# Decoder layer: two of sixteen feed-forward chunks computed query-major and turned, two norms halved, new orders of work

## What was changed

Chunks 1 and 3 are no longer made by `up`. For each query tile t an item `wide.t.0` multiplies with `xTH`/`xTL` of the tile as the stationary side and the weights of both chunks moving (2 x 128 columns, 12 matmuls of 256 columns); ScalarE copies the 128 x 256 result to SBUF (`copy.t.0`), and `up.1` and `up.3` become two float32 transposes each. The norm of tile 0 of the first layer and of tile 1 of the third is done in two halves of 256 columns, each with its transposes and copies; `project_wide` waits for both halves of its tile, `project_x` for the second only at its third k. The lists of all engines are written anew; the number of `warm` items stays 29.

```
+BESIDE = ((1, 3),)
+HALVED = {(0, 0), (2, 1)}
 PE_WORDS, start:
-xT.0.1 warm.14 warm.28 warm.12 xT.0.0 warm.18 xT.0.3 Q.0 xT.0.2 Q.1 K.0 K.1
+xT.0.1 xT.0.0.0 xT.0.0.1 warm x6 Q.2 xT.0.2 xT.0.3 Q.0 K.0 Q.1
 PE_WORDS, between the second and the third layer:
-Wo.1.1.0 Wo.1.1.1 Wo.1.1.2 sum.1.1 Wo.1.1.3 warm x7 xT.2.0 warm.13 warm.22 xT.2.1 warm.23 warm.27
-up.0 up.1 up.2 down.0 up.3 up.4 down.1 down.2 down.3 up.5 up.6 down.4
+Wo.1.1.1 sum.1.1 Wo.1.1.2 Wo.1.1.3 xT.2.0 warm x3 wide.0.0 xT.2.1.0 warm.21 xT.2.1.1 wide.1.0
+up.0 up.1 up.2 up.3 down.0 down.1 up.4 up.5 up.6 down.2 down.3 up.7 up.8
 ACT_WORDS, there:
-keep.1.1 high.xT.2.0 high.xT.2.1 gelu.0 gelu.1
+high.xT.2.0 keep.1.1 high.xT.2.1.0 high.xT.2.1.1 copy.0.0 copy.1.0 loadH.24 gelu.0 gelu.1
 DVE_WORDS, there:
-mv.6 norm.6 stats.7 mv.7 norm.7 low.xT.2.0 low.xT.2.1 hh.0 hl.0 loadH.23 loadH.24
+norm.6 stats.7 mv.7 low.xT.2.0 norm.7.0 norm.7.1 low.xT.2.1.0 low.xT.2.1.1 loadH.23 hh.0 hl.0
 SP_WORDS, start:
-x.1 x.3 x.0 x.2 dma.0 dma.4 dma.1 bias.1 dma.3
+x.1 x.0 dma.2 x.3 x.2 dma.0 dma.4 dma.1 dma.3
...
+            def project_wide(t, p):
+                name = "wide", t, p
+                take_banks(name)
+                places = sorted(place_of(("F", c)) for c in BESIDE[p])
+                step = places[1] - places[0]
+
+                def both(level, k):
+                    return W[:, places[0]:places[1] + 1:step, level, k * P:(k + 1) * P]
+
+                for c in BESIDE[p]:
+                    wait_low(pe, ("F", c))
+                pe.wait_ge(g_high, max(HIGHS["high", *part] for part in parts(2, t)))
+                dst, own = G(name)[:, 0:2 * P].rearrange("p (c n) -> p c n", c=2), slice(t * P, (t + 1) * P)
+                for k in range(KT):
+                    nc.tensor.matmul(dst, xTH[:, k, own], both(0, k), start=k == 0, stop=False)
+                    nc.tensor.matmul(dst, xTH[:, k, own], both(1, k), start=False, stop=False)
+                pe.wait_ge(g_done, max(DONE["low", *part] for part in parts(2, t)))
+                for k in range(KT):
+                    mm = nc.tensor.matmul(dst, xTL[:, k, own], both(0, k), start=False, stop=k == KT - 1)
+                mm.then_inc(g_full, 1)
+
+            def turn_wide(i):
+                p, c = beside(i)
+                pe.wait_ge(a_done, max(COPIES["copy", t, p] for t in range(QT)))
+                for t in range(QT):
+                    mm = nc.tensor.transpose(PS[:, UP_BANKS[i % 3], t * P:(t + 1) * P], aside(t, p)[:, c * P:(c + 1) * P], ident[:, :])
+                mm.then_inc(h_full, 1)
...
+            def copy_wide(t, p):
+                act.wait_ge(g_full, FULL["wide", t, p])
+                wait_weighed(act, *weighed_by(UNITS - 2, 0))
+                nc.scalar.activation(aside(t, p), G(("wide", t, p))[:, 0:2 * P], ACT.Copy).then_inc(a_done, 1)
...
-            def normed(i):
+            def normed(i, h=None):
...
+                nc.vector.tensor_scalar(xn(i)[:, columns_of(h)], x_in[:, t, columns_of(h)], mv[:, i, 0:1], rstd[:, i:i + 1], ALU.subtract, ALU.mult).then_inc(xn_dve, 1)
```

More of the change, by code:

```diff
@@ L102 @@
 PE_WORDS = words("""
[L103 to L114, removed]
@@ L115 @@
-    down.11 down.12 up.15 down.13 down.14 down.15
+    warm.27@3 warm.7@3 warm.2@3 xT.0.1@5 xT.0.0.0@0 xT.0.0.1@6 warm.9@7 warm.1@1 warm.5@1 warm.23@4 warm.24@0 warm.19@4 Q.2@3 xT.0.2@0 xT.0.3@2 Q.0@1
+    K.0@7 Q.1@4 M.0.1@5136 K.1@2 M.0.0@7605 K.2@1 V.0@7 M.1.1@2430 V.2@6 Q.3@0 turn.0@1 S.0.0@2345 V.1@1 v2.3@2 M.1.0@7065 S.0.1@1234 K.3@5 M.2.0@1407
+    V.3@2 turn.1@3 M.2.1@1607 S.1.0@2345 AV.0.0@6 AV.0.1 P.0 AV.0.2 S.1.1@0123 AV.0.3 K.4@4 turn.2@7 v2.2@5 S.2.0@0123 M.3.0@4765 AV.1.0@6 M.3.1@0173
@@ new lines @@
+    AV.1.1 P.1 S.2.1@2345 AV.1.2 AV.1.3 turn.3@1 K.5@7 S.3.0@2345 AV.2.0@0 AV.2.1 AV.2.2 AV.2.3 AV.3.0.0@1 S.3.1@3456 AV.3.0.1@2 AV.3.1.1 R.3.0.1 R.3.1.1
+    P.2 R.3.3.1 R.3.1.0 R.3.0.0 R.3.2.1 R.3.3.0 AV.3.1.0 AV.3.2.1 AV.3.3.1 R.3.2.0 AV.3.2.0 AV.3.3.0 Wo.0.1.0@3 Wo.0.1.1 Wo.0.1.2 Wo.0.1.3 Wo.0.0.0@5
+    Wo.0.0.1 Wo.0.0.2 Wo.0.0.3 K.6@2 xT.1.1@3 v2.0@7 v2.1@4 warm.17@1 K.7@1 xT.1.0@5 warm.8@7 warm.18@4 warm.25@4 Q.4@4 warm.11@1 warm.10@5 M.4.0@1507
+    M.4.1@6432 Q.5@0 Q.7@4 M.5.1@6731 turn.4@2 Q.6@5 S.4.0@1234 warm.14@0 warm.22@5 warm.15@5 warm.0@7 warm.26@5 M.5.0@6750 S.4.1@1234 AV.4.0@5 R.4.0
@@ new lines @@
+    AV.4.1 M.6.0@0674 turn.5@1 R.4.2 AV.4.2 AV.4.3 R.4.3 R.4.1 S.5.0@0123 warm.13@4 warm.28@6 warm.12@7 M.6.1@7465 S.5.1@0123 AV.5.0@6 R.5.1 M.7.0@5320
+    AV.5.1 R.5.3 M.7.1@7154 turn.6@2 AV.5.2 AV.5.3 S.6.0@0123 R.5.0 R.5.2 turn.7@4 warm.4@7 warm.16@7 S.6.1@0123 S.7.0@4567 AV.6.0@2 AV.6.1 AV.6.2 R.6.2
+    AV.6.3 R.6.0 R.6.1 R.6.3 AV.7.0.0@0 R.7.1.0 AV.7.1.0 AV.7.0.1@1 AV.7.1.1 R.7.0.0 S.7.1@4567 Wo.1.0.0@2 Wo.1.0.1 Wo.1.1.0@0 Wo.1.0.2 Wo.1.0.3 R.7.1.1
+    R.7.3.1 R.7.0.1 AV.7.2.1 R.7.2.1 AV.7.3.1 Wo.1.1.1 sum.1.1 Wo.1.1.2 Wo.1.1.3 xT.2.0@6 warm.20@1 warm.3@1 warm.6@2 wide.0.0@4 xT.2.1.0@2 warm.21@6
@@ L116 @@
+    xT.2.1.1@0 wide.1.0@6 up.0@02 up.1@31 up.2@4 up.3 down.0@65 down.1 up.4 up.5 up.6 down.2 down.3 up.7 up.8 down.4 up.9 down.5 down.6 up.10 down.7
+    down.8 up.11 down.9 up.12 up.13 up.14 down.10 down.11 down.12 up.15 down.13 down.14 down.15
 """)
 ACT_WORDS = """
-    high.xT.0.1 loadH.0 norm.3 high.xT.0.0 loadH.1 norm.2 high.xT.0.3 high.xT.0.2 high.Q.0 high.Q.1 high.K.0 loadH.6 loadH.2 loadH.9 high.Q.2 high.K.1
-    loadH.11 loadH.10 spread.0 exp.0.0 high.K.2 exp.0.1 loadH.12 exp.0.2 exp.0.3 spread.1 ctxH exp.1.1 exp.1.0 loadH.14 exp.1.3 exp.1.2 outH.0 high.Q.3
@@ L120 @@
[L120 to L123, removed]
@@ L124 @@
-    loadH.25 gelu.6 loadH.27 gelu.7 gelu.8 loadH.28 gelu.9 gelu.10 gelu.11 loadH.31 loadH.32 gelu.12 gelu.13 gelu.14 gelu.15
+    high.xT.0.1 high.xT.0.0.0 high.xT.0.0.1 loadH.0 norm.2 norm.3 high.Q.2 high.xT.0.2 high.xT.0.3 loadH.1 high.Q.0 high.K.0 loadH.6 high.Q.1 ctxH
+    high.K.1 loadH.11 loadH.10 loadH.7 high.K.2 spread.0 loadH.13 high.Q.3 exp.0.1 exp.0.0 take.v2.3 exp.0.3 exp.0.2 loadH.17 high.K.3 loadH.12 spread.1
+    exp.1.0 exp.1.1 exp.1.2 exp.1.3 high.K.4 spread.2 take.v2.2 exp.2.0 exp.2.1 exp.2.2 exp.2.3 outH.0 spread.3 high.K.5 exp.3.0 exp.3.1 outH.1 exp.3.3
@@ new lines @@
+    exp.3.2 outH.2 outH.3.1 outH.3.0 high.K.6 take.v2.0 take.v2.1 high.xT.1.1 high.xT.1.0 high.K.7 high.Q.4 high.Q.5 high.Q.7 spread.4 loadH.16 high.Q.6
+    exp.4.1 exp.4.0 loadH.21 exp.4.3 exp.4.2 spread.5 exp.5.0 exp.5.1 loadH.19 exp.5.3 exp.5.2 spread.6 outH.4 exp.6.0 exp.6.1 spread.7 outH.5 exp.6.3
+    exp.6.2 exp.7.1 exp.7.0 loadH.22 exp.7.2 outH.6 outH.7.0 exp.7.3 outH.7.1 high.xT.2.0 keep.1.1 high.xT.2.1.0 high.xT.2.1.1 copy.0.0 copy.1.0 loadH.24
+    gelu.0 gelu.1 gelu.2 gelu.3 gelu.4 gelu.5 gelu.6 gelu.7 loadH.27 loadH.28 gelu.8 gelu.9 gelu.10 gelu.11 loadH.31 gelu.12 gelu.13 gelu.14 gelu.15
@@ L125 @@
 """
 DVE_WORDS = """
[L127 to L138, removed]
@@ L139 @@
-    hl.9 hh.10 hh.11 hl.10 loadL.32 hh.12 hl.11 hl.12 hh.13 hl.13 hh.14 hl.14 hh.15 hl.15
+    stats.1 mv.1 stats.0 mv.0 norm.1 norm.0.0 loadH.2 norm.0.1 stats.3 stats.2 mv.2 low.xT.0.0.0 mv.3 low.xT.0.0.1 nmr.2 low.xT.0.1 nmr.3 loadH.4 loadL.0
+    loadH.3 loadL.4 low.Q.2 low.xT.0.2 loadH.5 low.xT.0.3 low.Q.0 loadL.1 loadH.8 low.K.0 loadL.6 loadH.9 max.0.1.0 loadL.9 max.0.1.3 low.Q.1 max.0.1.1
+    max.0.1.2 max.0.0.2 max.0.0.0 loadL.8 max.0.0.1 loadL.10 low.K.1 max.0.0.3 take.V.0 ctxL max.1.1.1 max.1.1.3 loadL.7 max.1.1.2 max.1.1.0 low.K.2
@@ new lines @@
+    loadL.11 low.Q.3 loadH.14 take.V.2 take.V.1 max.1.0.3 max.1.0.1 max.1.0.0 max.1.0.2 add.0.1 max.2.0.0 max.2.0.3 max.2.0.1 max.2.0.2 low.K.3 take.V.3
+    max.2.1.1 max.2.1.0 max.2.1.3 max.2.1.2 loadH.18 add.1.1 flip.0 inv.0 flop.0 divide.0 low.K.4 max.3.0.2 max.3.0.1 mask max.3.0.3 max.3.0.0 max.3.1.3
+    max.3.1.2 max.3.1.1 max.3.1.0 add.2.1 flip.1 inv.1 flop.1 divide.1 add.2.3 flip.2 inv.2 flop.2 low.K.5 divide.2 recip.3.1 divide.3.1 recip.3.0
+    outL.3.1 divide.3.0 outL.3.0 residual.0.1 stats.5 mv.5 norm.5 residual.0.0 stats.4 mv.4 low.K.6 norm.4 low.xT.1.1 low.xT.1.0 low.K.7 low.Q.4 max.4.0.2
@@ new lines @@
+    max.4.0.3 max.4.1.1 max.4.0.0 max.4.1.2 max.4.1.0 low.Q.5 max.4.0.1 max.4.1.3 max.5.1.3 max.5.1.2 low.Q.7 max.5.1.1 max.5.1.0 low.Q.6 max.5.0.2
+    max.5.0.0 loadH.20 max.5.0.1 max.5.0.3 max.6.0.1 max.6.0.3 max.6.0.0 loadH.15 flip.4 max.6.0.2 inv.4 flop.4 divide.4 max.6.1.2 max.6.1.3 max.6.1.0
+    max.6.1.1 max.7.0.0 max.7.0.2 max.7.0.1 max.7.0.3 max.7.1.1 max.7.1.0 max.7.1.3 max.7.1.2 flip.5 inv.5 flop.5 divide.5 loadL.20 flip.6 inv.6 flop.6
+    divide.6 recip.7.0 divide.7.0 outL.7.0 residual.1.0 stats.6 recip.7.1 mv.6 divide.7.1 outL.7.1 norm.6 stats.7 mv.7 low.xT.2.0 norm.7.0 norm.7.1
@@ L173, in full_counts @@
                 full[name] = n
-        elif item[0] in ("xT", "Q", "K", "V", "v2", "turn", "Wo"):
+        elif item[0] in ("xT", "Q", "K", "V", "v2", "turn", "Wo", "wide"):
             n += 1
@@ L184 @@
 NORMS_DVE = counted(DVE_ORDER, "norm")
-COPIES = counted(ACT_ORDER, "take", "spread", "keep")
```

(58 more changed lines are left out.)

27 lines of the change are left out of this document (15 added, 12 removed).

## The computation

```
x = x + self_attention(layernorm(x))          # 16 heads of 32, keys: 512 tokens of x
x = x + cross_attention(layernorm(x), ctx)    # causal, first 512 tokens of ctx, latent of 128
y = layernorm(x)
x = x + gelu(y @ proj1.T + b1) @ proj2.T + b2 # 512 -> 2048 -> 512, exact gelu
```

## The kernel as it stood

| what | us |
|---|---|
| median of the runs | 181.39 |
| the profiled execution, its own time | 181.37 |
| its span, slowest core (8 cores: 178.9 to 179.5) | 179.5 |
| TensorE busy | 168.1 (94%), 1900 matmuls |
| VectorE busy | 126.2 (70%) |
| ScalarE busy | 77.5 (43%) |
| GpSimd busy | 66.0 (37%) |
| matmuls of `warm`, L867 | 10.4 in 58 records |
| granted TensorE clock, mean | 1.00 |

### Profiler output for the unedited kernel

One profiled execution on the slowest core, in us unless ns is written; L12 is line 12 of the kernel. 1 busy time (PEld: TensorE's weight loads), 2 busy tenths in 40 slices (PEclk: granted clock), 3 DMA queues, 4 the chain that ended last, 5 costly groups with the idle time before them and its releaser, 6 DMA issues.

```text
span 179.5 us, 4533 instructions; the slowest of 8 cores (178.9 to 179.5 us)
## 1 busy us (share of the span) xinstructions
PE 168.1 (94%) x1900; PEld 133.3 (74%) x1900; DVE 126.2 (70%) x274; ACT 77.5 (43%) x124; POOL 66.0 (37%) x50
## 2 busy tenths in 40 slices
PE   3779999999999999999998898999999999999992
PEld 3778777767576457788785665877889899989881
DVE  2696996688698979788894689167558344888233
ACT  5173561642837287217355634630262361333200
POOL 3324844069150857411500393116201940009400
PEclk9999999999999999999999999999999999999999
DMA  7799939600303000037070000000702994430003
GB/s 155 251 311 336 321 124 249 224 0 0 121 0 117 5 4 4 0 133 217 4 232 7 4 4 0 4 4 0 226 12 62 226 256 160 119 117 5 0 0 117
DMA packets 6787, 18.51 MB, mean 103 GB/s; under 512 B 880, under 2 KB 1264, under 8 KB 6768
## 3 DMA queue, kind: packets, MB, share of 16 engines
q1 hardware_dynamic: 6624, 18.10, 34.1%
q10 hardware_dynamic: 144, 0.13, 0.2%
HBM read 17.71 MB, written 0.52 MB: 102 GB/s over the span
## 4 chain that ended last, share of the span: by engine, by line
PE 81%; DVE 8%; DMA 3%; ACT 3%; issue 2%; SPq 0%; DVEq 0%
PE PS L668 10%; PE PS L669 9%; PE PS L670 9%; PE PS L691 9%; PE PS L815 9%; PE PS L692 8%; PE PS L695 8%; PE PS L799 7%; PE PS L767 5%; DVE PS L1004 4%; DMA x_in<-x 3%; ACT PT L614 2%; PE PS L684 2%; PE PS L808 2%; PE PS L867 2%
## 5 line engine op out<-in xcount | busy, mean ns | idle before, releaser
L453 POOL TENSOR_TENSOR W<-W_raw,W 128x1024 fp32r<-128x1024 f32 (+1 forms) x17 | 38.9, 2303 | 61.4 <-ACT W L570 45.8
L614 ACT ACTIVATE PT<-PS 128x1024 f32<-128x1024 f32 (+3 forms) x32 | 26.0, 862 | 15.8 <-PE PS L808 15.6
L691 PE MATMUL PS<-xTH,W 128*128 128x256 f32 (+1 forms) x112 | 31.2, 306 | 0.6 <-ACT xTH L584 0.3
L692 PE MATMUL PS<-xTH,W 128*128 128x256 f32 (+1 forms) x112 | 30.3, 298 | 0.0
L691 PEld LDWEIGHTS PS<-xTH,W 128*128 128x128 f32 x112 | 21.3, 190 | 4.1 <-issue 2.2
L692 PEld LDWEIGHTS PS<-xTH,W 128*128 128x128 f32 x112 | 21.3, 190 | 0.8
L453 DVE TENSOR_TENSOR W<-W_raw,W 128x1024 fp32r<-128x1024 f32 (+1 forms) x16 | 19.5, 1227 | 1.2 <-ACT W L570 1.2
L999 DVE TENSOR_REDUCE m_cols<-PS 128x1 f32<-128x512 f32 x32 | 19.8, 682 | 0.6 <-PE PS L767 0.5
L570 ACT ACTIVATE W<-W_raw 128x1024 fp32r<-128x1024 f32 (+1 forms) x20 | 19.1, 970 | 2.6 <-DMA W_raw<-weights 1.9
L1004 DVE CUSTOM_DVE_ANT_0 PS<-PS,mask_qk 128x512 f32<-128x512 f32 (+1 forms) x32 | 16.8, 591 | 4.8 <-PE PS L767 4.8
L695 PE MATMUL PS<-xTL,W 128*128 128x256 f32 (+1 forms) x112 | 19.7, 298 | 0.0
(11 more groups left out here) (107 smaller groups left out, 291.0 us busy)
## 6 DMA issues: line engine op xcount, KB each, us to landing
W_raw<-weights SPq DMA_DIRECT2D x25, 512.0 KB, 5.7
W_raw<-halves SPq DMA_DIRECT2D x8, 256.0 KB, 7.3
x_in<-x SPq DMA_DIRECT2D x4, 256.0 KB, 4.4
biases<-rows SPq DMA_DIRECT2D x3, 256.0 KB, 7.0
mask_qk<-masks SPq DMA_DIRECT2D x1, 256.0 KB, 12.1
C_raw<-ctxT SPq DMA_DIRECT2D x1, 256.0 KB, 8.0
out<-x_in SPq DMA_DIRECT2D x1, 256.0 KB, 2.3
mask_kq<-masks SPq DMA_DIRECT2D x1, 128.0 KB, 10.2
```

Of the source, the lines that this page charges most:

```text
L453: engine.tensor_tensor(low(name, 0, width_of(name)), raw(name), high(name, 0, width_of(name)).bitcast(F32), ALU.subtract).then_inc(wL_read ...
L614: nc.scalar.activation(PT[:, slot(u, k), :, q0:SHARE], PS[:, b:b + HPG, half + q0:half + SHARE], ACT.Exp, scale=SCALE).then_inc(s_done, 1)
L691: nc.tensor.matmul(dst, high(w, at, P), xTH[:, k, own], start=k == 0, stop=False)
L692: nc.tensor.matmul(dst, low(w, at, P), xTH[:, k, own], start=False, stop=False)
```

## Expected

The prediction took the feed-forward stage to be bound by TensorE's gapless matmuls. From 181.4 us: -0.9 matmul work, +0.5 ScalarE's queue, -0.3 other orders gave 180.7 us, range 179.7 to 181.9.

## Timing with the edit

The changed kernel takes 187.47 us (median of four runs, 186.82 to 188.02); beside it the kernel before took 181.46 us (181.27 to 183.64, four runs). The ratio is 1.03, 95% interval 1.025 to 1.035: slower by 6 us. The profiled execution took 187.81 us.

What follows compares the result with a forecast made beforehand.

Steps and rivals of the forecast that it cites:

- Matmul work of the seam: Feed-forward start: two ups leave the bound stretch (-2.88), tile 1's wide product (+1.44) and four transposes (+0.56) join: -0.9 us.
- ScalarE's queue ahead of the first down product: Behind the second wide product: first down starts 4.2 us later, TensorE has 3.4 us of work; +0.3 to +0.8, taken +0.5.
- The way to the other side: Start: later norms delay key projections by 1 us, ScalarE's queue eats the whole 0.9 us; 182.2 us; chance of slower 0.22.
- Table load in that queue: Before the first gelu: the table load, 1.28 us, no longer hidden by the first up, follows a copy and weight split.
- First product of the second tile: Feed-forward start: halved norm could bring it forward some 0.3 us, but the first wide product delays the transposes; counted 0.
- Other orders: Earlier keys for layer two and another start may save a little of the few remaining waits: -0.3 us, an estimate.

Runs made afterwards that it cites:

- the first four experiments: Kernel before with only the seam changed (1.0101); changed kernel with first layer as before (1.0146), maxima ahead of splits (1.0245), or six more early warm products (1.0103).

## Looking back

### Why the prediction was wrong

The forecast was a small gain, 180.7 us; the kernel became 6 us slower, 187.47 us.

The main cause is the new order of the first layer, which makes one of the eight cores late. On the core that sets the time in the trace, 5.7 of its 6.7 us are lost before the first value projection (started at 25.96 us before, at 31.63 us after), while the core that fares best loses 0.15 us there. Three things add up on the late core. It comes to its first key projection 2.1 us later (14.20 to 16.30 us), and its matmuls run at full speed from 13.1 us in place of 5.6 us. Then two weight splits of VectorE run beside two bias additions of GpSimd (20.39 us, 2.99 us for both) and take 1.59 and 1.78 us instead of 0.68 and 0.69 us; the maxima that free the banks of the next score products stand behind them, and TensorE waits 1.8 us. Then the granted clock is 0.50 for 3.4 us, which costs 1.5 us; two other executions had a late core, 2 us and more behind most others, at a mean clock of 1.000. The kernel before has such a lengthened split too, on every core (1.57 or 1.78 us ahead of the same maxima), and no wait: two projections stood between the two score products, 5.28 us from start to start, where one stands now, 3.88 us. With the bias additions alone moved to a later place in GpSimd's list all splits took their short times, and the kernel was 1.4 us faster than the changed kernel on the same chip (186.14 for 187.52 us). A late start alone is not enough: in a kernel with the first layer's old order three cores came to the first key projection as late (16.2 to 16.6 us) and ended only 2 us behind the others. With the first layer put back as before, the spread of the cores fell from 5.3 to 1.1 us and the ratio to the kernel before, on another chip, was 1.015. So a part of the loss stays without the late core: of the 2.7 us that this ratio means there, 1.3 us between the first value projection and the last output product and 0.3 us in the seam, the stretch from there to the last matmul, are losses of the changed kernel too, and 0.8 us are that kernel's own making. The Trainium skill, "SBUF — State Buffer", section "SBUF: two separate sides", says that VectorE and GpSimd share one pair of ports as an exclusive lock, which a VectorE instruction with two SBUF inputs or in a two-port mode needs, and that the one who comes second is blocked for the whole of the other's instruction. The trace agrees: the additions end at 21.68 and 23.39 us, the two splits 0.55 us behind each, at 22.23 and 23.94 us, the maxima, which read PSUM, keep their 0.68 us, and where a split began first it was the addition that took longer (2.03 for 1.29 us).

Point by point:

- **Matmul work of the seam, -0.9 us.** Two products of chunks (`up`) less, one wide product and four transposes more on the path. The matmul spacing of 0.12 us holds in the trace after, and so does the term.
- **ScalarE's queue ahead of the first down product.** It was put at 4.2 us behind the second wide product, and measured at 4.08 us. The mechanism and its length were right. What it costs was mis-sized: TensorE idles 0.9 us in it, where +0.5 was taken out of a stated +0.3 to +0.8. The way to the other side, which has the whole 0.9 us eaten, was right in this one place.
- **Table load in that queue.** It takes 1.28 us, and the first gelu starts 0.01 us behind it. The Trainium skill, "ScalarE: Activation LUTs", section "What ACT_TABLE_LOAD costs", gives about 1283 ns for the load and about 1380 ns of drain beside it for every switch. The trace agrees with the load; no drain shows here, where the split ahead of the load ends at 136.75 us and the load starts at 136.77 us.
- **First product of the second tile, counted 0.** It came 0.25 us later, as the first wide product now ends behind the norm of tile 1. The seam was to bring -0.4 us; it cost +0.3 us on every core, and +0.39 us when it was the only change.
- **Other orders (earlier keys for layer two, another start), -0.3 us.** This is the step that failed. It was an estimate without a row behind it, put on the larger part of the diff, and it hid two losses: +1.7 us at the start by the median of the eight cores and +5.7 us on the slowest, and +0.9 to +1.3 us between the first value projection and the last output product. In that middle stretch two projections, 1.4 us of matmuls, had gone forward into waits of the first layer. On core 4 the part ahead of the first output product grew by 1.2 us, so that 0.2 us were gained. Behind it, six warm products filled the hole that the two had left, which became 0.1 us shorter instead of 1.4; then 0.4 us were gained and, with five more warm products, 0.7 us lost. Together that is +1.3 us. It is read from the traces; the kernel with the first layer as before loses the 1.3 us behind the first output product too.
- **The way to the other side (a start that is later by late norms).** It named the right place, a later start, and priced it at 1 us of late key projections, 182.2 us in all (its own terms, 0.9 and 1 us with the -0.3 kept, add up to 182.1). The first key projection was in fact 0.6 us later by the median of the cores. It left out what hangs behind: VectorE's list, full from there on, and, on some cores, a clock that fell to 0.50 behind a wait of TensorE. Turning the order of splits and maxima on VectorE only moved the wait of TensorE to the value projection (1.9 us there, ratio 1.0245).
- **The slowest core.** All terms were worked out on one core, where all eight behaved alike. The start now hangs on when the x tiles land: on the slow core the second tile landed at 5.91 us, on the others at 4.1 to 4.9 us. The bias rows land almost together on all cores (20.3 to 21.3 us), so that a core that is late with its list meets the additions with other splits. Two profiled executions of the changed kernel, on two chips, each had one late core, 185.8 and 186.2 us, and in both it was the core that was latest at its first key projection.

What stays open: how the 5.7 us divide as causes, since a late start, the collision and the slow clock were never taken away one by one on one chip; on cores with a like start the collision alone was worth 0.5 to 0.7 us. Six early warm products brought the ratio to 1.0103, but moved both clock and collision; together with the later additions they gave 1.0001, which can't be told from the additions alone (1.0038). Nor was the changed kernel timed on the chip of the first four experiments, so that the ratio of 1.015 with the first layer as before and the changed kernel's 1.03 stand on two chips.

### What to carry to other kernels

When a diff rewrites the order of a stretch, give that stretch a term of its own and read the first 30 us on all cores, not one; a number without a row is the place to widen the range. Before moving work on VectorE or GpSimd, look at what the other runs at that moment, above all where an item that frees a bank for TensorE is queued behind it, and count the work of TensorE that stands between the product that fills the bank and the one that needs it: that is the slack that hides such a meeting. Warm products taken from ahead of the first real work bring the full speed later (13.1 for 5.6 us here); what that costs by itself was not shown.
